# Decoder layer with a mixture of experts: ten shared-expert products moved into the attention's last steps, late pieces spread, last barrier removed

### Which function is being tuned?

```python
x = x + self_attention(layernorm(x), Wq, bq, Wk, bk, Wv, bv)        # x: 64 x 64 x 256, 16 heads, 4 groups
x = x + cross_attention(layernorm(x), ctx_512, ctx_512, Wc, bc)
h = layernorm(x).reshape(4096, 256)
scores = softmax(h @ gate_weight.T)                                  # 64 experts
topk_w, topk_i = top 6 of the 64, inside the best 3 of 8 groups
slot = expert * 96 + min(position in the expert's list, 95)          # capacity 96; the last slot is shared
buf[slot] = h[token]
out = (silu(buf @ Wg.T) * (buf @ Wu.T)) @ Wd.T                       # per expert, 176 hidden
y = sum over the 6 of out[slot] * topk_w
shared = (silu(h @ Sg.T) * (h @ Su.T)) @ Sd.T                        # 352 hidden
x = x + y + shared
```

### Which lines change?

Three things. First, the shared expert's weights are loaded in the attention phase, into the space of a finished key buffer, and ten of its up products run in the last steps of that phase: all six of group 0 (saved to SBUF by ScalarE) and four of group 1 (left in their PSUM banks). Second, two late pieces instead of eight run before the first expert, and the other 28 are spread over all 64; GpSimd's search for the last token comes earlier. Third, the third phase becomes a part of the second, with semaphore waits in place of the barrier; the sums are loaded over finished buffers, and all sixteen overflow sums on VectorE stand ahead of the first result. The diff, cut:

```diff
+GE = 5
+MC = [(0, 128), (128, 128), (256, MS - 256)]
+AT = {2 * NT + k: (k,) for k in range(8)} | {2 * NT + 8: (8, 9)}
+SAVED = 6
+SOON = SAVED + 4
...
+                if g == 2 * NG + 1:
+                    sp.wait_ge(s_sc, 4 * (2 * NG - 1))
+                    sp.dma_start(mem["sgu"], w["sgu"].rearrange("(c p) n -> p c n", p=128)).then_inc(s_shw, 16)
+                    sp.dma_start(mem["sd"][:, 0:2, :], w["sd"][0:256].rearrange("(c p) n -> p c n", p=128)).then_inc(s_shw, 16)
+                    sp.dma_start(mem["sd"][0:MS - 256, 2, :], w["sd"][256:MS]).then_inc(s_shw, 16)
...
+            def shared_up(k):
+                i, u = k // 6, k % 6
+                (m0, n), half = MC[u // 2], u % 2
+                if k == 0:
+                    pe.wait_ge(s_shw, 48)
+                    pe.wait_ge(s_sub, 2 * NT)
+                if u == 0:
+                    pe.wait_ge(*saved(("XN1", NG + i)))
+                if k >= 4:
+                    pe.wait_ge(s_shs, k - 3)
+                for c in range(2):
+                    at = half * MS + m0
+                    last = nc.tensor.matmul(mem["banks"][(k + 2) % 4][0:n, :], mem["sgu"][:, c, at:at + n],
+                                            xnT[:, c, TOK * i:TOK * (i + 1)], start=c == 0, stop=c == 1)
+                last.then_inc(s_shu, 1)
...
+                for k in AT.get(m, ()):
+                    shared_up(k)
...
+            def shared_save(k):
+                n, half = MC[k // 2][1], k % 2
+                act.wait_ge(s_shu, k + 1)
+                nc.scalar.copy(mem["su" if half else "sg"][0:n, k // 2, :], mem["banks"][(k + 2) % 4][0:n, :]).then_inc(s_shs, 1)
...
+                for k in AT.get(m - 1, ()):
+                    if k < SAVED:
+                        shared_save(k)
...
-    AHEAD = 8
+    AHEAD = 2
+    SLOTS = {(NE - 1) * (k - AHEAD) // (len(LATE) - AHEAD): k for k in range(AHEAD, len(LATE))}
 
     def at_slot(e):
 
-        k = AHEAD + e // 2
-        return k if e % 2 == 0 and k < len(LATE) else None
-
-    s_in = sem("shared_weights")
+        return SLOTS.get(e)
+
+    def ups(g, u):
+
+        return 6 * g + u + 1 - SOON
+
+    def silus(g, u):
+
+        return u // 2 + 1 if g == 0 else 3 + 6 * (g - 1) + u + 1
...
+            for h in range(2):
+                sp.dma_start(lastsb[NE * h:NE * (h + 1), :], w["lasts"]).then_inc(s_last, 16)
+            sp.wait_ge(s_gu, NE)
+            sp.wait_ge(s_d, NE)
+            sp.wait_ge(s_over, 1)
+            sp.wait_ge(s_add, GE)
+            for k in range(2):
+                sp.wait_ge(s_s[k], 16 * NE // 2)
+            for g in range(NG):
+                sp.dma_start(y0[:, g], sums[0][g]).then_inc(s_y[g], 16)
+                sp.dma_start(y1[g], sums[1][g]).then_inc(s_y[g], 16)
...
             def early_up(g):
                 for u in range(6):
-                    if g >= 1:
-                        pe.wait_ge(s_sil, 6 * (g - 1) + u + 1)
+                    if ups(g, u) <= 0:
+                        continue
+                    if g >= 2:
+                        pe.wait_ge(s_sil, silus(g - 1, u))
                     up(g, u, P[u]).then_inc(s_up, 1)
...
-            pe.wait_ge(s_in, 48)
-            early_up(0)
             for g in range(1, GE):
                 early_up(g)
                 early_down(g - 1)
-            pe.wait_ge(s_sil, 6 * (GE - 1) + 1)
+            pe.wait_ge(s_sil, silus(GE - 1, 0))
             pe.wait_ge(s_tok, 7)
             nc.tensor.transpose(P[0][0:CAP, 0:NE], tokf[NE:128, :], ident[NE:128, NE:128]).then_inc(s_tt, 1)
             early_down(GE - 1)
...
+            pe.wait_ge(s_last, 32)
+            pe.wait_ge(s_over, 1)
+            pe.wait_ge(s_xe, NE)
+            pe.wait_ge(s_o, NE)
+            pe.wait_ge(s_ladd, GT * (NG - GE))
+            for b in range(2 * NG):
+                if b >= 8:
+                    pe.wait_ge(s_xo, b - 7)
+                for t in range(2):
+                    at = 256 * (b % NG) + 128 * t
+                    rows = weight_rows(NG + b // 2)
+                    last = nc.tensor.matmul(P[b % 8][:, E * t:E * (t + 1)], wt[rows, at:at + 128], lastsb[rows, :],
+                                            start=True, stop=True)
+                last.then_inc(s_ov, 1)
...
             def gate(g):
                 for c, (m0, m) in enumerate(MC):
-                    act.wait_ge(s_up, 6 * g + 2 * c + 1)
-                    if g >= 1:
-                        act.wait_ge(s_hid, 3 * (g - 1) + c + 1)
+                    if g == 0:
+                        nc.scalar.activation(sg[0:m, c, :], sg[0:m, c, :], ACT.Silu).then_inc(s_sil, 1)
+                        continue
+                    if ups(g, 2 * c) > 0:
+                        act.wait_ge(s_up, ups(g, 2 * c))
+                    act.wait_ge(s_hid, 3 * (g - 1) + c + 1)
                     nc.scalar.activation(sg[0:m, c, :], P[2 * c][0:m, :], ACT.Silu).then_inc(s_sil, 1)
-                    act.wait_ge(s_up, 6 * g + 2 * c + 2)
+                    if ups(g, 2 * c + 1) > 0:
+                        act.wait_ge(s_up, ups(g, 2 * c + 1))
                     nc.scalar.copy(su[0:m, c, :], P[2 * c + 1][0:m, :]).then_inc(s_sil, 1)
...
+            for g in range(NG):
+                act.wait_ge(s_res, g + 1)
+                act.dma_start(out_rows[g], X[:, GT * g:GT * (g + 1), :]).then_inc(s_out, 16)
+            act.wait_ge(s_out, 16 * NG)
...
             hidden(1)
+            last_token()
             nc.gpsimd.iota(tk[:], pattern=[[-UNIT, NT * 64]], base=NT * 128 * UNIT, channel_multiplier=0,
                            allow_small_or_imprecise_dtypes=True).then_inc(s_tk, 1)
             add(0)
             hidden(2)
             add(1)
-            last_token()
...
-            for k in range(2):
-                pool.wait_ge(s_s[k], 16 * NE // 2)
+            for g in range(NG):
+                pool.wait_ge(s_y[g], 32)
+                nc.gpsimd.tensor_tensor(y0[:, g], y0[:, g], y1[g], ALU.add).then_inc(s_sum, 1)
...
-def final_phase(nc, ctx, mem, w):
...
+            def overflow(b):
                 dve.wait_ge(s_ov, b + 1)
                 xt = X[:, 2 * b:2 * b + 2, :]
                 nc.vector.tensor_tensor(xt, P[b % 8][:].rearrange("p (t e) -> p t e", e=E), xt, ALU.add).then_inc(s_xo, 1)
...
+            dve.wait_ge(s_add, GE)
+            dve.wait_ge(s_ladd, GT * (NG - GE))
+            for b in range(2 * NG):
+                overflow(b)
...
             for g in range(NG):
-                if 2 * g + 4 < 2 * NG:
-                    over(2 * g + 4)
-                    over(2 * g + 5)
                 dve.wait_ge(s_sum, g + 1)
                 dve.wait_ge(s_xo, 2 * g + 2)
-                rows = slice(GT * g, GT * (g + 1))
-                nc.vector.tensor_tensor(X[:, rows, :], X[:, rows, :], y0[:, rows, :], ALU.add).then_inc(s_x, 1)
+                x = X[:, GT * g:GT * (g + 1), :]
+                nc.vector.tensor_tensor(x, x, y0[:, g], ALU.add).then_inc(s_res, 1)
...
+        mem["kbd"] = [sb(f"kbd{k}", [128, 2, GB, HQ, S]) for k in range(2)]
+        old = [k[:].rearrange("p c b h q -> p (c b h q)") for k in mem["kbd"]]
+        room = dict(sgu=(0, 0, 2, 2 * MS), sd=(0, 4 * MS, 3, E), sg=(0, 4 * MS + 3 * E, 3, TOK), su=(1, 0, 3, TOK),
+                    hT=(1, 3 * TOK, 3, TOK), sh=(1, 6 * TOK, GT, E))
+        for name, (k, at, c, n) in room.items():
+            mem[name] = old[k][:, at:at + c * n].rearrange("p (c n) -> p c n", n=n)
...
+        mem["banks"] = [mem["Sc"][k // 2][:, k % 2] for k in range(4)] + [mem["O"][:]] + [r[:] for r in mem["ring"]]
```

More of the change, by code:

```diff
@@ L254, in attention_phase @@
     s_te = sem("experts_step")
+    s_shw = sem("shared_weights")
+    s_shu = sem("shared_up")
+    s_shs = sem("shared_saved")
     s_pk = sem("pack_matrix")
@@ L985, in _ @@
                     residual(m - 1)
-GE = 5
 def late_pieces():
@@ L1008, in moe_phase @@
         mem[k] for k in ("xg", "xT", "sil", "hid", "wcol", "own", "lastone", "lastrow"))
+    lastsb = mem["lastsb"]
     P = mem["banks"]
-    sgu, sd, wgu, wd = w["sgu_sb"], w["sd_sb"], w["wgu_sb"], w["wd_sb"]
+    sgu, sd, wgu, wd = mem["sgu"], mem["sd"], w["wgu_sb"], w["wd_sb"]
     s_w = w["s_w"]
-    MC = [(0, 128), (128, 128), (256, MS - 256)]
+    y0 = xnT[:].rearrange("p c n -> p (c n)").rearrange("p (g t e) -> p g t e", t=GT, e=E)
+    wgu_words = wgu[:].rearrange("p j n -> p (j n)")
+    y1 = [wgu_words[:, GT * E * g:GT * E * (g + 1)] for g in range(5)]
+    y1 += [tk[:, GT * E * g:GT * E * (g + 1)] for g in range(2)]
+    y1 = [y.rearrange("p (t e) -> p t e", e=E) for y in y1] + [sh]
+    sums = [y[0:NT * 128, :].rearrange("(g t p) e -> g p t e", p=128, t=GT) for y in w["sums"]]
+    out_rows = w["out"].rearrange("(g t p) e -> g p t e", p=128, t=GT)
     XP, GP, DP = P[0:2], P[2:4], P[4:6]
@@ L1063, in moe_phase @@
     s_l = [sem(f"last_stored{j}") for j in range(EB)]
+    s_last = sem("lasts")
+    s_y = [sem(f"sums_loaded{g}") for g in range(NG)]
+    s_ov = sem("overflow_rows")
```

(40 more changed lines are left out.)

### Where does the old version spend its time?

The page is one execution under the profiler, slowest core; times in us unless marked ns, Lnnn a source line. Parts: engine busy times, 40 slices in busy tenths (PEclk is TensorE's granted clock), DMA queues, the critical chain, the costliest instruction groups (busy, mean ns, idle before and its releaser), DMA issues. The chain is left out here.

```text
span 786.1 us, 17024 instructions
## 1 busy us (share of the span) xinstructions
PE 663.1 (84%) x6417; PEld 479.6 (61%) x6417; DVE 452.3 (58%) x1142; ACT 337.1 (43%) x636; POOL 347.1 (44%) x380
## 2 busy tenths in 40 slices
PE   1699999998799989999853999799999999985092
PEld 0366666666677667667622465458788789874072
DVE  3266766678868989899757592113333334432067
ACT  2377777767658767676531322112222222221000
POOL 5012222213534354343121346546776777667263
PEclk9899999999989999999975999899999999998555
DMA  7123333255453322221116300017999999984298
GB/s 234 27 58 83 76 80 66 66 93 103 104 101 72 70 70 59 51 63 35 35 40 176 107 1 0 2 50 184 235 241 250 239 247 253 271 229 58 32 359 279
DMA packets 112065, 94.27 MB, mean 120 GB/s; under 512 B 59761, under 2 KB 95857, under 8 KB 111985
## 3 DMA queue, kind: packets, MB, share of 16 engines
q1 hardware_dynamic: 96368, 74.57, 35.7%
q0 software_dynamic: 10240, 14.16, 10.1%
q10 hardware_dynamic: 5376, 4.46, 1.8%
HBM read 60.26 MB, written 24.50 MB: 108 GB/s over the span
## 5 line engine op out<-in xcount | busy, mean ns | idle before, releaser
L1304 POOL DMA_INDIRECT sum_d<-outs,targets x64 | 91.8, 1434 | 40.4 <-issue 15.8
L745 DVE TENSOR_REDUCE mx<-Sc 128x16 f32<-128x1024 f32 x64 | 78.3, 1223 | 36.7 <-PE Sc L415 36.4
L1159 PE MATMUL bank<-xT,wgu_sb 128*88 128x96 f32 x1024 | 95.1, 246 | 0.3 <-ACT xT L1228 0.3
L1104 PE MATMUL bank<-xnT,sgu_sb 128*128 128x512 f32 (+1 forms) x192 | 87.8, 607 | 8.7 <-DMA sd_sb<-in_sd_dram 8.7
L1159 PEld LDWEIGHTS bank<-xT,wgu_sb 128*88 128x88 f32 x1024 | 89.3, 157 | 0.6 <-issue 0.5
L621 ACT COPY ET<-ring 128x512 f32<-128x512 f32 x128 | 68.9, 589 | 40.5 <-PE ring L427 37.9
L443 PEld LDWEIGHTS O<-vbd,ET 128*64 128x64 f32 x2048 | 66.5, 138 | 29.4 <-issue 16.7
L749 DVE TENSOR_TENSOR E<-Sc,mx 128x1024 f32<-128x1024 f32 x64 | 78.4, 1225 | 6.9 <-DVE mx L745 0.5
L1373 DVE TENSOR_TENSOR hid<-sil,bank 88x192 f32<-88x192 f32 x64 | 22.4, 350 | 104.2 <-ACT sil L1234 104.2
L427 PE MATMUL ring<-ident,E 128*128 128x128 f32 x512 | 69.7, 280 | 12.3 <-ACT E L660 12.3
L443 PE MATMUL O<-vbd,ET 128*64 128x34 f32 x2048 | 73.6, 225 | 3.6 <-ACT ET L621 3.0
(11 more groups left out here) (179 smaller groups left out, 1110.0 us busy)
## 6 DMA issues: line engine op xcount, KB each, us to landing
wgu_sb<-in_wgu_dram SPq DMA_DIRECT2D x64, 352.0 KB
wd_sb<-in_wd_dram SPq DMA_DIRECT2D x64, 176.0 KB
sum_d<-zeros SPq DMA_DIRECT2D x16, 524.0 KB, 6.3
y<-sum_d SPq DMA_DIRECT2D x16, 512.0 KB, 9.7
kbd<-kT SPq DMA_DIRECT2D x248, 32.0 KB, 2.2
X<-in_x_dram SPq DMA_DIRECT2D x8, 512.0 KB, 6.6
rows_d<-xhT SPq DMA_DIRECT2D x8, 512.0 KB, 3.0
out_dram<-X ACTq DMA_DIRECT2D x8, 512.0 KB, 4.9
```

Of the source, the lines that this page charges most:

```text
L745: nc.vector.reduce_max(mx[:, m % 2, :], sc, AX.X).then_inc(s_mx, 1)
L1104: last = nc.tensor.matmul(out[0:m, :], sgu[:, e, k * MS + m0:k * MS + m0 + m], xnT[:, e, TOK * g:TOK * (g + 1)], start=e == 0, stop=e == 1)
L1159: last = nc.tensor.matmul(GP[e % 2][0:MH, CAP * u:CAP * (u + 1)], wgu[:, j, 4 * MH * c + MH * u:4 * MH * c + MH * (u + 1)], xT[:, e % 2, c ...
L1304: pool.indirect_dma_start(w["sums"][e % 2], bass.IndirectOffsetOnAxis(ap=targets[:, e:e + 1], axis=0), outs[:, e % EB, :], None, compute_o ...
```

### How long did it take before?

| | |
|---|---|
| median of 3 runs | 786.46 us (784.27 to 787.48) |
| profiled execution | 788.03 us, span 786.1 us |
| busy in the span: PE, DVE, ACT, POOL | 663.1, 452.3, 337.1, 347.1 us |
| DMA | 94.27 MB, mean 120 GB/s |
| granted TensorE clock, mean | 0.924 |

### What was expected?

TensorE was taken to set the pace, DMA the final 42 us. Experts start about 33 us earlier at 498 and end near 692; sums load 8 to 10 us later, the end shrinks 1 to 2: 744 us, range 733 to 759.

### What happened to the run time?

Faster: a run takes 5.6% less time than it did.

The changed kernel takes 743.65 us (median of 4 runs, 740.68 to 744.89); the kernel before took 786.97 us beside it. The ratio is 0.944, with a 95% interval of 0.938 to 0.949. The profiled execution took 740.68 us, with a span of 738.7 us. The mean granted clock rose from 0.924 to 0.956, DMA moved the same 94.27 MB.

The account below looks back on a forecast made before the run.

Parts of the forecast that it names:

- TensorE ahead of the token list: Before the token list, where VectorE idles 19.10 us for TensorE: ten fewer products save 17.4 us, the weight wait 7.5.
- A routing chain 4 us longer: In the attention's end: most of the ten products fit into TensorE's gaps; 4 us added for a longer routing chain.
- 9 us leave the stretch before the first expert: Before the first expert: six late pieces (four ups, two downs, about 9 us) move into the expert stage.
- other waits there shrink by 3 to 5: Before the first expert: waits other than the six late pieces shrink by 3 to 5 us; experts start at about 498.
- the expert stage ends near 692: Expert stage: grows by 9 us, less 4 or 5 for its last stretch, which waited for gathers; ends near 692.
- From the last expert to the loads of the sums: After the experts: no seven scatters left and no barrier, so sums load 8 to 10 us after the last expert, not 24.
- The final stretch bound by DMA: The final 42 us of loads, sums and stores: bound by DMA, 1 to 2 us taken off.
- The way to the other side: Routing chain to stores: products at half clock (about 20 us more), GpSimd behind, overflow products delay stores: 790 us; slower 0.01.

### Why was the prediction right?

The prediction was 744 us, with a range of 733 to 759, and the kernel took 743.65. The work ahead of the token list and the end of the experts had the right size and the right reason. Three other steps missed. The cost in the attention's end was too high, the shorter waits ahead of the first expert did not come, and the last stretch did not shrink. These were small, and the first largely made up for the others; that the total came within 1 us is in part luck. Luck too is the length of the end: it was forecast along the loads, and another chain ended last.

**The main cause.** About 43 us were won by four parts of the change, each sized by a run or a trace:

| part | worth | shown by |
|---|---|---|
| ten up products moved into the attention's last steps | 12 to 14 us | put back alone: 757.43 us against 743.65 and 745.36 |
| late pieces spread over all experts | 11 to 13 us | put back alone: 756.41 us |
| shared weights loaded during the attention | 7.7 us | 82.7 us from VectorE's first search (the start of the second phase) to the transposed token list before, 75.0 with early weights and the products still behind |
| no barrier ahead of the last phase | 7.2 us | barrier and old order of the sums put back: 752.57 us against 745.36 on the same chip |

Together 38 to 42 us, against 42.7 measured between the kernel before (788.08) and the changed one (745.36) on one chip. No single part is the cause. The products and the weights act ahead of the token list, where TensorE set the pace. The spread pieces act mostly ahead of the first expert, where six fewer of them run: with the old placing that stage took 29.5 us against 19.0 in the second profile of the changed kernel, the experts 1.3 us less, and the way from the last weighing to the end 4.0 us more (55.0 against 51.0). The barrier acts at the end alone.

**TensorE ahead of the token list: -17.4 for ten products, -7.5 for the weights.** Right. With the products put back the list came 75.0 us after VectorE's first search instead of 57.9 or 59.6, which is 15.4 to 17.1 more, and the weights were worth 7.7. The sign that this was safe to add up stood in the trace before: VectorE waited 19.10 us for TensorE at the list. It still waits 8.59, so there was slack for all of it. That slack also means that GpSimd's earlier search for the last token was not needed for the list; this is read from the trace (VectorE takes its result up at 466.0, GpSimd had it at 443.1), and was not tried.

**A routing chain 4 us longer: too high.** The products stand in TensorE's queue between the steps of the last group's routing. The stage from the last exponential of the attention to VectorE's first search took 37.2 us before, 37.0 with the products put back, and 38.0 or 39.7 with them, so they cost 1 to 2.7 us. The prediction said that most of them fit into gaps, but the window that it read had 8.1 us of gaps for 17.2 us of products. They fit because they are spread from 389.6 to 416.8 us, and because they keep TensorE's clock up: between 400 and 418 us the granted clock was 0.59 before and 0.50 with the products put back, and 1.00 with them. The routing's own pieces then run at 2.4 instead of 1.2 GHz; the logits of the last group took 1.93 us instead of 3.65. The Trainium skill, "TensorE: Matmul & The Clock Gate", section "Part 1: The HAM clock gate", says that the clock has two levels and that activity releases the throttle; the trace agrees, with 0.50 and 1.00.

**Late pieces: 9 us leave the stretch before the first expert, other waits there shrink by 3 to 5, the expert stage ends near 692.** Right but for the other waits. From the list to the first expert it takes 17.7 to 19.0 us instead of 29.3, and 29.5 with eight pieces there again. So the six pieces are worth 10 to 12 us and the other waits shrink by nothing. The first expert starts at 494.4 us in one profile and 499.2 in another, for 498 foretold. The expert stage grew by 4.3 us (193.3 for 189.0), where 9 less 4 or 5 were foretold: it holds six pieces more but no longer waits for gathered rows, which took 4.4 us at its end before. The last weighing comes at 687.7 or 692.5 us.

**From the last expert to the loads of the sums 8 to 10 us instead of 24.** Right: 9.3 and 8.1 us. The reason named was the right one, and both halves of it are needed. From the last weighing to the last scatter it took 12.5 us before, 12.9 with only the late pieces put back in their old places, and 2.2 to 8.0 in the six profiles with them spread. From that scatter to the loads it took 11.8 us before, 12.0 with the barrier and the old order put back, and 3.4 without. While late pieces come between experts, an expert takes 3.0 us, and GpSimd keeps up with a gather and a scatter each. Without them TensorE needs 2.35 us (the last experts' activations on ScalarE come that far apart), and GpSimd and its DMAs can't follow: with the old placing TensorE was busy 34.2 of 40 us towards the end and waited 5.8 us for gathered rows. So spreading six more pieces over the experts cost 1.3 us, and what they filled was GpSimd's time.

**But that was not what ended last.** In the changed kernel the chain goes from the last weighing over the overflow products (the shared last slots, 64 matmuls on TensorE at a granted clock of 0.50, 693.0 to 719.2 us) to VectorE's results and the last store. The time from the last weighing to the end shows it: 51.0, 51.0 and 50.5 us in three profiles with this order, spread pieces and no barrier, while the last scatter came 5.8, 4.7 and 4.1 us after that weighing. The loads are not far behind. With results and overflow sums in turn the chain runs over the loads, and the last stretch takes 41.2 us against 41.7 and 42.9.

**The final stretch bound by DMA and 1 to 2 us shorter: wrong.** It took 41.7 and 42.9 us, for 41.6 before. It loads 16 times 512 KB and stores 8 times 512 KB, but the DMA engines are not full in it: while loads run they show a share of 1.10 and 348 GB/s, and over the whole stretch 0.93 and 302 GB/s (0.92 and 303 before). In the changed kernel all sixteen overflow sums stand ahead of the first result, so the first result comes 22.8 us after the first load, and the engines fall to a share of 0.41 from 724 to 728 us, when the loads have landed and most stores are still to come. The later that first result, the longer the stretch: 15.4 us after the first load with the late pieces put back in their old places (38.6 us in all, DMA share 1.00), 22.8 to 24.7 us in three profiles (41.7 to 42.9), 29.1 us with the barrier put back alone (45.6, with DMA at 0.00 from 742 to 746 us). In the old order the first result comes 10.7 us after the first load, but the last sum comes later, and the end runs empty instead (a share of 0.30 in the last 5 us). The Trainium skill, "Trainium Kernel Development and Optimization", section "Key Constraints", says that transfers issued from several engines run on the same 16 DMA engines; the trace agrees, with a share of 1.10 for loads alone and 1.09 with ScalarE's stores beside them.

**The way to the other side.** It took the half clock in the routing chain, GpSimd behind as before, and every store delayed by the overflow sums, for 790 us. The clock stayed at 1.00 in the steps with the products and GpSimd kept up. The third came true in small: the overflow sums are done only at 719.9 us and leave the gap at 724, which costs about as much as the old order's gap at the end. With a barrier it is a real loss: with barrier and the changed order the kernel took 758.16 us, with barrier and the old order 752.57.

**What stays open.** Why TensorE's clock drops between 382 and 386 us, and again between 426 and 430, in some executions and not in others. The first drop follows 1.7 us without work in both profiles of the changed kernel, the second 2.1 us, and each costs 1.7 us when it comes; the kernel before had the first in its profile too. Not tried either is an order that lets the first result out about 15 us after the first load; with the pieces put back it came there, and the last stretch was the shortest, 38.6 us.

### What carries over to other kernels?

Before moving work off a busy engine, ask which wait ends last at the point where the paths meet: VectorE's 19 us of idleness at the list said that every microsecond taken from TensorE there would count. Filler work belongs where another engine sets the pace, and spread as evenly as that engine needs it: bunched at the front, it delays the first expert by 10 us and leaves a last third in which scatters pile up, for 4 us more at the end. Ask for the chain that ended last before calling a stretch bound by DMA: a mean share of 0.93 hid a gap, as full engines showed 1.10. And if a barrier is taken out or put in, look again at the order of the work behind it: the order that cost nothing without the barrier cost about 5 us with it.

### What did the runs show of the hardware?

- A barrier behind GpSimd's scatters costs more than waits for the same scatters: from the last scatter's issue to the next transfer it took 10.7 us with the barrier (697.09 to 707.75, 702.26 to 712.99), and 3.4 us with waits on the scatters' own semaphores (693.56 to 696.97).
- Adding matmuls to a stretch with gaps can cost less than their time: ten products of 1.72 us, put between 389.6 and 416.8 us, lengthened a 37.0 us stage by 1.0 to 2.7 us. From 400 to 418 us the granted clock went from 0.50 up to 1.00, with TensorE busy for 17.7 instead of 8.8 us.
- The DMA engines moved 348 GB/s while only the loads of the sums ran (712 to 716 us), and 386 GB/s with stores beside them (719 to 723 us, with results and overflow sums in turn), at shares of 1.10 and 1.09.
- The same kernel's profiles differ by steps of 1.7 us, each with a short stretch at a granted clock of 0.5 to 0.6 (382 to 386 and 426 to 430 us); two such steps are most of the 4.7 us between the spans 738.7 and 743.4.
